# The place of one transfer of row maxima in the sync engine's order

**Profiler page.** One profiled execution on the slowest core, in us unless ns is written; L12 is line 12 of the kernel. 1 busy time (PEld: TensorE's weight loads), 2 busy tenths in 40 slices (PEclk: granted clock), 3 DMA queues, 4 the chain that ended last, 5 costly groups with the idle time before them and its releaser, 6 DMA issues. The chain is left out here.

```text
span 803.8 us, 17110 instructions
## 1 busy us (share of the span) xinstructions
PE 628.5 (78%) x4397; PEld 355.6 (44%) x4398; DVE 507.8 (63%) x1469; ACT 379.7 (47%) x837; POOL 423.7 (53%) x523
## 2 busy tenths in 40 slices
PE   2247895996978996979969997689886189999950
PEld 0123342543534543435435453466654156666630
DVE  6647774874766775759757771688887334445425
ACT  1203472572653763735735756456465034444420
POOL 6662472562652761835735734277877425555540
PEclk9999998997988998989988999799999679999985
DMA  2221112112022022122121102412121122222208
GB/s 53 88 84 68 41 42 97 40 67 83 27 76 80 24 89 73 35 83 75 42 97 39 55 15 67 187 44 66 50 66 58 36 54 72 76 73 74 77 26 313
DMA packets 43428, 56.43 MB, mean 70 GB/s; under 512 B 6577, under 2 KB 34101, under 8 KB 41536
## 3 DMA queue, kind: packets, MB, share of 16 engines
q1 hardware_dynamic: 37856, 45.01, 17.4%
q0 software_dynamic: 4352, 8.47, 3.1%
q10 hardware_dynamic: 1152, 2.10, 0.7%
HBM read 32.34 MB, written 23.21 MB: 69 GB/s over the span
## 5 line engine op out<-in xcount | busy, mean ns | idle before, releaser
L625 DVE TENSOR_REDUCE mneg<-A 128x1 f32<-128x256 f32 x496 | 224.0, 486 | 123.2 <-PE A L784 116.2
L511 ACT ACTIVATE Pb<-SB 128x512 f32<-128x512 f32 (+1 forms) x256 | 177.5, 702 | 185.4 <-PE SB L806 184.7
L777 PE MATMUL A<-Ks,Qs 128*128 128x256 bf16 x496 | 135.7, 312 | 17.3 <-DMA Ks<-parts_dram 8.7
L806 PE MATMUL SB<-Qs,Ks 128*128 128x384 bf16 (+1 forms) x512 | 116.1, 311 | 42.2 <-DMA Qs<-mT 36.5
L389 POOL TENSOR_SCALAR_AFFINE_SELECT Pb<-Pb 128x512 f32<-128x512 f32 x96 | 61.0, 635 | 134.0 <-ACT Pb L511 133.1
L784 PE MATMUL A<-mask,ident 128*128 128x128 bf16 x496 | 125.7, 254 | 3.7 <-issue 3.7
L1576 POOL DMA_INDIRECT results<-y,xt x72 | 70.7, 982 | 72.1 <-issue 37.8
L816 PE MATMUL PV<-Pb,Va 128*32 128x256 f32 (+1 forms) x1024 | 99.3, 461 | 1.6 <-POOL Pb L394 1.5
L806 PEld LDWEIGHTS SB<-Qs,Ks 128*128 128x128 bf16 x512 | 37.2, 99 | 128.3 <-issue 93.5
L394 POOL TENSOR_SCALAR_AFFINE_SELECT Pb<-Pb 128x512 f32<-128x512 f32 x96 | 61.3, 639 | 48.1 <-ACT Pb L511 47.3
L1680 PE MATMUL UP<-w_up,xT 128*128 x144 | 80.8, 644 | 1.5 <-ACT xT L1589 1.0
(11 more groups left out here) (205 smaller groups left out, 1056.4 us busy)
## 6 DMA issues: line engine op xcount, KB each, us to landing
xt<-expert_rows SPq DMA_DIRECT2D x72, 65.0 KB, 1.8
yb<-results SPq DMA_DIRECT2D x8, 512.0 KB, 6.9
parts_dram<-qp SPq DMA_DIRECT2D x9, 384.0 KB, 2.5
parts_dram<-kp SPq DMA_DIRECT2D x9, 384.0 KB, 2.5
Qs<-parts_dram SPq DMA_DIRECT2D x16, 192.0 KB
Ks<-parts_dram SPq DMA_DIRECT2D x16, 192.0 KB
xb<-in_x SPq DMA_DIRECT2D x9, 256.0 KB, 2.8
base_dram<-base SPq DMA_DIRECT2D x9, 256.0 KB, 2.1
```

Source lines behind the costliest of these rows:

```text
L511: act.activation(Pb[:, kt, 2 * half:2 * half + 2, 0:w], SB[u % 2][:, :, 0:w], ACT.Exp).then_inc(act_exp, 1)
L625: nc.vector.tensor_reduce(mneg[:, par, qb * HG + h:qb * HG + h + 1], bank_of(step, n, banks)[:, 0:window(qb)[1]], AX.X, ALU.max, negate=Tr ...
L777: nc.tensor.matmul(out[:, 0:w], Qs[pg][:, h // 2, qb * P:(qb + 1) * P], Ks[pg][:, k_slot(h), lo:lo + w], start=True, stop=True)
L806: mm = nc.tensor.matmul(SB[u % 2][:, j, 0:w], Ks[p][:, k_slot(h), kt * P:(kt + 1) * P], Qs[p][:, h // 2, lo:lo + w], start=True, stop=True)
```

**Timings so far.**

| | before |
|---|---|
| time, median of 3 runs | 804.48 us (803.59 to 806.23) |
| the profiled execution: time, span | 805.52 us, 803.8 us |
| granted TensorE clock, mean | 0.927 |
| TensorE matmuls busy | 628.5 us (78%) |
| VectorE busy | 507.8 us (63%) |
| GpSimd busy | 423.7 us (53%) |
| ScalarE busy | 379.7 us (47%) |

**Computes.**

```python
q, k, v = split(einsum('btd,ed->bte', layernorm(x), w_in) + b_in)
scores = einsum('bhqd,bhkd->bhqk', q, k) * scale
scores = where(abs(q_index - k_index) <= 128, scores, -1e30)
attn = softmax(scores, axis=-1)
ctx = einsum('bhqk,bhkd->bhqd', attn, v)
x = x + (xn + ctx @ w_out.T + b_out) + quantized_ffn(xn)
```

**Patch.** At the head of the loop body the sync engine waits for the second step's maxima of the current batch and issues their two transfers; the load of x and the query loads of the next batch follow, where they stood ahead of it. Nothing else differs.

```diff
         def body(b, p, first, last):
             o = 1 - p
+            place_max(STEPS * b + 1, 1, p)
             if not last:
                 wait(pool_b0, b + 2)
                 wait(dve_xn, NT * (b + 2))
@@ -264,7 +265,6 @@
                 if not first:
                     wait(pe_B, SLOTS * b)
                 load_q(b + 1, o)
-            place_max(STEPS * b + 1, 1, p)
             if not last:
                 load_k(b + 1, o)
             if not first:
```

**Outcome.** Change in run time: +5.5%.

| | before | after |
|---|---|---|
| time, median of 8 runs each, side by side | 804.29 us (802.8 to 807.32) | 848.99 us (847.33 to 851.76) |
| ratio to before, 95% interval | | 1.0552 (1.0532 to 1.0573) |
| the profiled execution: time, span | 805.52 us, 803.8 us | 851.01 us, 849.3 us |
| granted TensorE clock, mean | 0.927 | 0.904 |
| TensorE matmuls busy | 628.5 us | 639.6 us |

The change made the kernel slower by 44.7 us.

What follows compares the result with a forecast made beforehand. TensorE was taken to set the pace, its stop moving to unit 16 behind the loads: 28 + 2.5 + 2.5 + 26.5 = 59.5 us per batch against 57.7, up to 11 us over six, somewhat over half taken: 811 us (796 to 821).

Steps and rivals of the forecast that it cites:

- The stop of TensorE: Middle batches: the 7.2 us wait for the second step's maxima at unit 8 moves to unit 16, as long as before.
- the length of a batch after the change: Loop per batch in the middle batches: 59.5 us after the change, against about 57.7 us before.
- 28 us from unit 16 to the next second-step maxima: First term of the new loop per batch: unit 16 to the next maxima takes 28 us, as before the change.
- 2.5 us from the maxima to the loads: Term of the new loop per batch: the query loads start 2.5 us behind the second step's maxima.
- 26.5 us of draining: Term of the new loop per batch: query and key loads drain some 26.5 us from their start, and unit 16 waits.
- 57.7 us: Distance of one batch's loads to the next's before the change, about 57.7 us, compared with the new 59.5 us.
- up to 11 us: Total growth over six batches from the longer loop, 59.5 against about 57.7 us: at most 11 us.
- 3.7 us for every batch: Head of the loop body: query loads start at about 183.1 instead of 179.4 us, 3.7 us later.
- The slow restart behind a stop: Units behind an idle stretch run slower, adding about 2.5 us per batch: 14.1 us for eight units against 11.6.
- Somewhat over half: Share taken of the up to 11 us over six batches, since other engines may hide the slow restart.

**Why the prediction was wrong.**

The prediction was right on the direction and on the mechanism, and far too small in the size: 811 us (796 to 821) against 848.99.

The main cause of the measured outcome: the maxima's wait at the head of the body holds back the query and key loads behind it. Unit 16, the first unit of the third step, cannot run until all of them and the third step's maxima behind them have landed, some 27 to 28 us after the first load is issued, and with nothing else in their way they set the length of a batch. The loads started 43.8 us later in sum against their batches' maxima, and the batches, counted from one batch's second-step maxima to the next's, grew by 46.2 us. With that wait alone, in the old order of transfers, the kernel took 839.24 us, against 804.29 before. With the loads early and the maxima sent by ScalarE it took 800.94 us. With the start as late and the key loads left out it took 767.97 us.

Point by point:

- The stop of TensorE was to move from unit 8, the first of the second step, to unit 16 and to stay as long. It moved, as foreseen, but is longer: 7.23 us became 9.55 us in the batch that was read, 36.5 us became 67.0 us in all.
- The step that failed is the length of a batch after the change. The prediction added up 28 us from unit 16 to the next second-step maxima, 2.5 us for units that run slower behind a stop, 2.5 us from the maxima to the loads and 26.5 us of draining, 59.5 us, set this against 57.7 us from one batch's loads to the next's before, and took the difference of 1.8 us six times, up to 11 us. Counted the same way, from first load to first load, the six distances measured 60.0, 61.1, 67.4, 60.0, 67.1 and 59.0 us, where they had been 54.6, 56.4, 57.7, 57.3, 56.5 and 53.9 us: 38.1 us more. So 59.5 us was about right for four of them. It was 7.6 to 7.9 us short for the two in which the program's loop, which holds two of the eight batches, turns between unit 16 and the next maxima, as the 28 us leave that turn out: this stretch had taken 26.6 to 26.9 us in the batches without a turn, but 33.1 us in the very batch that was read (210.06 to 243.13), which became 35.7 us (226.40 to 262.14). And 57.7 us, the longest of the six distances before, was taken for all.
- Before the change the turn did not show in these distances: in batches 3 and 5, behind a turn, the loads had gone out 6.0 and 6.5 us ahead of the maxima, and the stop at unit 8 had been only 2.9 and 0 us. The change ties all loads to the maxima. So these batches lost 9.7 and 10.1 us of start, where the prediction had 3.7 us for every batch, from one in which the loads had gone out only 0.6 us ahead. That the batches differ could be seen in the waits before: 36.5 us in seven waits with a longest one of 8.5 us cannot be seven equal ones of 7.2 us.
- The first batch had no place in the sum. Its loads had gone out 5.6 us ahead of its maxima; they now went out at 77.36 us instead of 68.44, 8.9 us later. With the 38.1 us this makes 47.0 us, against 45.5 us between the two profiled executions.
- The 26.5 us of draining held: the last key load landed 26.9 us behind the first load's issue in the batch that was read (198.39 to 225.28), and had done so after 26.55 us before (179.44 to 205.99). Unit 16 started 28.0 us behind the first load, as it also waits for the third step's maxima, 1.0 us behind the last key load. base_r, which stands between the two, landed 16.4 us after its issue, where it had taken 14.4 us before. With base_r ahead of the loads unit 16 came after 26.1 us in that batch.
- The slow restart behind a stop, 2.5 us, was there: the stretch from unit 16 to the next second-step maxima grew by 1.4 to 2.7 us in each of the seven batches. "Somewhat over half" of the 11 us had been taken because other engines might hide it; they did not. TensorE's busy time rose by 11.1 us, to 639.6 us.

The growth of 46 us, by what it was spent on: 67.0 less 36.5 = 30.5 us more of stops for transfers, 11.1 us more of busy time of TensorE, and 4.5 us more of short waits for VectorE's maxima (2.7 us before, 7.2 after), 46.1 us together. The last two are read for the whole kernel and for the loop of layer 0, not batch by batch.

The later transfer of x did no harm by itself: VectorE waited 9.8 us in all for x in the changed kernel, and went on waiting for it, 1.1 to 1.9 us per batch, in the kernel without the key loads, which took 767.97 us.

At unit 16 the third step's maxima land last, in all seven batches of the changed kernel: 0.3 us behind the last key load in the first and 1.0 us in the others, and the unit starts 0.1 us behind them. They are held by the key loads ahead of them in the queue; without the key loads neither stops TensorE.

What stays open is whether another layout of the loads, over more DMA engines, would shorten the drain; it was not tried.

**What to carry to other kernels.**

In an engine that issues transfers in order, a wait is paid by everything behind it: before a small urgent transfer is moved ahead of large ones, ask when the large ones now start and which later unit needs them. A visible stop for one transfer can be the shadow of a longer drain; taking it away gains nothing until the drain starts earlier or gets shorter. And before one batch is taken for all, compare several, above all those at a loop's turn, where queues run ahead of engines.

**What the runs showed of the hardware.**

The loads of queries and keys drain slowly, and unevenly over the DMA engines. While nothing but the last key loads and what stands behind them in the queue was in flight, the share of the 16 DMA engines was 0.12 to 0.14, about two of them, at 46 to 57 GB/s. Of the sixteen landings that complete base_r, issued behind the key loads at 209.48 us, thirteen came by 212.85, one at 215.44 and the last two only at 225.27 and 225.93. A store of 256 KB from 128 partitions, issued at 226.86 us (x1s to memory), moved 131 GB/s as a mean of a 2 us stretch. The Trainium skill, on the page "DMA: Bandwidth & Descriptors", section "Rules for kernel authors", says that an outermost dimension smaller than 16, such as a leading broadcast of a few copies, confines a transfer to at most that many engines; two thirds of these loads have an outermost dimension of 3 or 2, and a share of two engines at their end agrees with it.

A small transfer that ScalarE issued landed early mostly because it was issued early, and less because its queue is another. In batch 2 ScalarE issued the maxima at 179.29 us, 1.3 us after the first load, and they landed at 187.08; the sync engine, which issues them behind all query loads, came to them at 185.72, and they landed at 195.8. From issue to landing this is 7.8 against 10.1 us, where with no loads ahead it took 2.4 us (195.80 to 198.2, the changed kernel). In batches 3 and 5 ScalarE too issued them behind all query loads, and they landed 15.3 and 14.5 us behind the first load, against 17.5 and 15.3 us in the kernel before; the query loads alone needed 14.9 us. The Trainium skill, on the page "DMA: Bandwidth & Descriptors", section "Queues, rings and completion order", says that each DMA engine takes turns between the queues that it has work for. These landings do not show that the small transfer got past the loads in this way.

After a stop the units run slowly at first: with TensorE idle from 217 us on the granted clock read 0.51 in the stretch from 219 to 221, and still 0.50 from 227 to 229, when TensorE had been busy again since 226.4.
